# Numeric rows of two chunks moved between the last layer's looked-up rows

**Trace summary.** How to read it: one execution, slowest core, us unless ns; L and a number is a source line. 1 busy time by engine, 2 the same in 40 slices (tenths; PEclk the granted TensorE clock), 3 DMA queues, 4 the chain that set the end, 5 groups by cost and what they waited for, 6 DMA issues and landing times.

```text
span 414.1 us, 4579 instructions; the slowest of 8 cores (412.7 to 414.1 us)
## 1 busy us (share of the span) xinstructions
PE 380.1 (92%) x1806; PEld 321.7 (78%) x1806; DVE 331.6 (80%) x254; ACT 275.1 (66%) x240; POOL 53.3 (13%) x37
## 2 busy tenths in 40 slices
PE   0769589999989999999998999999999998899997
PEld 0547279987969998997886998989987766587886
DVE  2568778777797986888979698688778998798896
ACT  3566665655657675758866575875967885667774
POOL 3888860000000001001110000200000000000000
PEclk9998779999999999999998999999999999999999
DMA  8999999999999999999999999999999999999990
GB/s 227 314 335 333 329 327 348 342 346 335 334 344 330 348 350 337 344 348 333 322 330 346 346 348 337 347 345 337 346 319 341 337 348 327 342 344 345 344 305 26
DMA packets 18430, 135.45 MB, mean 327 GB/s; under 512 B 2421, under 2 KB 2822, under 8 KB 5990
## 3 DMA queue, kind: packets, MB, share of 16 engines
q1 hardware_dynamic: 17486, 134.19, 95.9%
q0 software_dynamic: 896, 0.92, 1.0%
q10 hardware_dynamic: 28, 0.05, 0.0%
HBM read 135.03 MB, written 0.13 MB: 326 GB/s over the span
## 4 chain that ended last, share of the span: by engine, by line
PE 56%; DMA 28%; DVE 8%; ACT 6%; issue 1%; SPq 0%; ACTq 0%; DVEq 0%
PE ps L643 53%; DMA raw<-stream 28%; DVE w_lo L564 6%; ACT w_hi L450 5%; PE ps L594 1%; DVE xT_hi L481 1%; DVE x L492 1%; PE ps L601 1%; ACT xT_hi L388 1%; ACT wfh L397 0%; PE ps L705 0%; PE ps L765 0%; PE ps L698 0%; PE ps L615 0%; DVE x L509 0%
## 5 line engine op out<-in xcount | busy, mean ns | idle before, releaser
L564 DVE TENSOR_TENSOR w_lo<-raw,w_hi 128x2624 fp32r<-128x2624 f32 (+11 forms) x163 | 291.8, 1828 | 70.2 <-ACT w_hi L450 67.4
L450 ACT CAST w_hi<-raw 128x2624 fp32r<-128x2624 f32 (+11 forms) x163 | 243.8, 1530 | 95.0 <-DMA raw<-stream 92.9
L643 PE MATMUL ps<-w_hi,xT_hi 128*128 128x438 f32 (+3 forms) x252 | 60.4, 374 | 1.1 <-ACT w_hi L450 1.1
L643 PE MATMUL ps<-w_lo,xT_hi 128*128 128x438 f32 (+3 forms) x252 | 58.4, 365 | 1.4 <-DVE w_lo L564 1.4
L643 PE MATMUL ps<-w_hi,x0T_hi 128*128 128x512 f32 (+4 forms) x194 | 57.2, 372 | 0.9 <-ACT w_hi L450 0.9
L643 PE MATMUL ps<-w_hi,xT_lo 128*128 128x438 f32 (+3 forms) x252 | 58.0, 364 | 0.0
L643 PE MATMUL ps<-w_hi,x0T_lo 128*128 128x512 f32 (+4 forms) x194 | 56.3, 367 | 0.0
L643 PE MATMUL ps<-w_lo,x0T_hi 128*128 128x512 f32 (+4 forms) x194 | 50.3, 371 | 1.7 <-DVE w_lo L564 1.7
L643 PEld LDWEIGHTS ps<-w_lo,xT_hi 128*128 128x128 f32 (+1 forms) x252 | 45.7, 188 | 6.2 <-DVE w_lo L564 3.6
L643 PEld LDWEIGHTS ps<-w_hi,xT_hi 128*128 128x128 f32 (+1 forms) x252 | 45.6, 192 | 6.1 <-issue 2.1
L643 PEld LDWEIGHTS ps<-w_hi,xT_lo 128*128 128x128 f32 (+1 forms) x252 | 47.0, 191 | 2.8
(11 more groups left out here) (73 smaller groups left out, 170.7 us busy)
## 6 DMA issues: line engine op xcount, KB each, us to landing
raw<-stream SPq DMA_DIRECT2D x60, 1312.0 KB
raw<-stream SPq DMA_DIRECT2D x27, 1024.0 KB
raw<-stream SPq DMA_DIRECT2D x6, 1313.0 KB
raw<-stream SPq DMA_DIRECT2D x4, 1280.0 KB
raw<-stream SPq DMA_DIRECT2D x8, 512.0 KB, 16.2
raw<-stream SPq DMA_DIRECT2D x3, 656.0 KB
raw<-stream SPq DMA_DIRECT2D x2, 867.0 KB
raw<-stream SPq DMA_DIRECT2D x4, 352.0 KB, 14.7
```

The source lines that it names most:

```text
L450: nc.scalar.copy(slot(w_hi, i, a, b), slot(raw, i, a, b)).then_inc(s_hi, 1)
L564: nc.vector.tensor_tensor(slot(w_lo, i, a, b), slot(raw, i, a, b), slot(w_hi, i, a, b), ALU.subtract).then_inc(s_lo, 1)
L643: return nc.tensor.matmul(ps[:, ph.bank0 + c, 0:n], st[where, pos, :], moving[where, a:a + n], start=start, stop=stop, skip_group_check=ph ...
```

**Starting point.**

| what | before |
|---|---|
| median of 3 runs | 415.49 us (414.45 to 415.7) |
| profiled execution, its own time | 416.57 us |
| span of its slowest core (core 2) | 414.1 us |
| PE / DVE / ACT busy, share of the span | 92% / 80% / 66% |
| weight stream | 134.19 MB, 95.9% of 16 engines' span |
| mean granted TensorE clock, by core | 0.971 to 0.988 |
| chain that ended last | PE 56%, DMA 28%, DVE 8%, ACT 6% |

**Task.**

```
u, it   = user_emb[user_input], item_emb[item_input]          # 64 each
num_vec = numeric_feats[:, :, None] * num_W[None] + num_b     # 13 x 64 = 832
cat_vec = cat_tables looked up, 26 x 64
x0 = concatenate([u, it, num_vec, cat_vec])                   # D = 2624
x = x0
for i in range(4):
    x = x0 * (x @ Wc[i] + bc[i]) + x                          # Wc[i]: 2624 x 2624
h = relu(x0 @ W0 + b0)                                        # 1024 wide
for i in range(3):
    h = relu(h @ Wh[i] + bh[i])
return sigmoid(concatenate([x, h]) @ Wf + bf)
```

**Patch.** N3, the numeric rows of the last cross layer, is split. Its first four chunks stay ahead of the last dense layer, in banks 0 to 3. The numeric rows of the other two, 512 columns each, become a phase N5 that uses banks 6 and 7 (free once the dense layers are read out) and stands in four tiles inside L3: two ahead of L3's tile 4, one ahead of tile 6, one ahead of tile 7. So L3's chunks 4 and 5 are opened by L3's tile 0, and their folded rows are added at tile 9 instead of in tile 0. H2a and H2b now follow one another between N3 and L3. The chunks are reordered (the two narrow ones are now 0 and 2), and L3's blocks with them; the sizes of L3's tiles, in their order, stay as they were, and so do the bytes. Copies and subtractions of the folded rows move with the tiles.

```diff
-CROSS_L3 = [512, 512, 352, 226, 512, 512]
+CROSS_L3 = [352, 512, 226, 512, 512, 512]
+N_EARLY = 4
...
-L3_BLOCKS = [(LAST[k:k + n], span) for span, sizes in (((0, 2), [2, 2, 2, 2]), ((4, 5), [4, 4]), ((5, 6), [4, 4]),
-                                                       ((2, 3), [4, 4]), ((3, 4), [6, 2]))
+L3_BLOCKS = [(LAST[k:k + n], span) for span, sizes in (((3, 5), [2, 2, 2, 2]), ((5, 6), [4, 4]), ((1, 2), [4, 4]),
+                                                       ((0, 1), [4, 4]), ((2, 3), [6, 2]))
...
-N3_BLOCKS = [(FULL_NUM[k:k + n], span) for n, span in ((3, (2, 4)), (2, (0, 2)), (2, (4, 6))) for k in range(0, 6, n)]
+N3_BLOCKS = [(FULL_NUM[k:k + 3], span) for span in ((2, 4), (0, 2)) for k in (0, 3)]
...
-    Phase("N3", ("w3t", 0), "num", CROSS_L3, 0, [[(NUM_ROWS[6], 6)]] + [slabs for slabs, _ in N3_BLOCKS], half=0,
-          spans=[span for _, span in N3_BLOCKS], closing={2, 5, 8}, cuts={2: 1, 5: 1, 8: 1}),
+    Phase("N3", ("w3t", 0), "num", CROSS_L3[:N_EARLY], 0, [[(NUM_ROWS[6], 6)]] + [slabs for slabs, _ in N3_BLOCKS], half=0,
+          spans=[span for _, span in N3_BLOCKS], closing={2, 4}, cuts={2: 1, 4: 1}),
+    Phase("N5", ("w3t", 0), "num", CROSS_L3[N_EARLY:], DENSE_BANK, [[(NUM_ROWS[6], 6)]] + NUM_PAIRS,
+          col0=sum(CROSS_L3[:N_EARLY]), half=0, cuts={3: 1}),
...
-INSIDE = {("L1", 7): "Mb", ("L2", 7): "H0b", ("N3", 2): "H1b", ("N3", 6): "H2a", ("N3", 7): "H2b"}
-ORDER = ["N0", "NM", "L0", "Ma", "L1", "H0a", "L2", "H1a", "N3", "L3"]
+INSIDE = {("L1", 7): "Mb", ("L2", 7): "H0b", ("N3", 2): "H1b"}
+N5_INSIDE = {("L3", 4): (0, 1), ("L3", 6): (2,), ("L3", 7): (3,)}
+ORDER = ["N0", "NM", "L0", "Ma", "L1", "H0a", "L2", "H1a", "N3", "H2a", "H2b", "L3"]
...
+        TILES += [(PH["N5"], _k) for _k in N5_INSIDE.get((_name, _t), ())]
...
-LOGIT_OUT = {("N3", 7): [6], ("L3", 2): [7], ("L3", 11): [0], ("L3", 12): [1], ("L3", 13): [4]}
-LOGIT_AT_END = [5, 2, 3]
-DENSE_LOGIT = ("L3", 6)
-FW_HEADS = {("NM", 1): ("N0", 0, 6), ("L0", 1): ("NM", 0, 2), ("N3", 5): ("N3", 2, 4), ("N3", 6): ("N3", 0, 2)}
...
-FW_PRODUCTS = {("L0", 13): [0, 1, 2, 3, 4, 5], ("N3", 8): [0, 1, 2, 3]}
-FW_LAST = ("L3", 0), 2
+LOGIT_OUT = {("L3", 0): [6], ("L3", 2): [7], ("L3", 11): [3], ("L3", 12): [4], ("L3", 13): [5]}
+LOGIT_AT_END = [1, 0, 2]
+DENSE_LOGIT = ("L3", 10)
+FW_HEADS = {("NM", 1): ("N0", 0, 6), ("L0", 1): ("NM", 0, 2), ("N3", 4): ("N3", 2, 4), ("H2b", 0): ("N3", 0, 2), ("L3", 8): ("N5", 0, 2)}
...
+FW_PRODUCTS = {("L0", 13): [0, 1, 2, 3, 4, 5], ("H2b", 1): [0, 1, 2, 3], ("L3", 9): [4, 5]}
...
                 for st in [st for st in operands(ph) if st is not None]:
                     for c in some:
                         pe.wait_ge(s_hi, piece_with(i, c, off))
-                        product(i, c, st, pos, w_hi[:, i % HEADS], off)
+                        opens_bank = (ph.name, t) == ("L3", 0) and c >= N_EARLY and st is operands(ph)[0]
+                        if opens_bank:
+                            pe.wait_ge(s_x_kept, c - X_KEPT[0] + 1)
+                        product(i, c, st, pos, w_hi[:, i % HEADS], off, start=opens_bank)
...
                 if num:
-                    pe.wait_ge(s_f, 2 if ph.name == "N3" else 1)
+                    pe.wait_ge(s_f, 2 if ph.name in ("N3", "N5") else 1)
+                    if opens and ph.name == "N5":
+                        pe.wait_ge(s_part, 2)
...
                     for n, some in enumerate(in_piece):
-                        if (at, n) == FW_LAST:
-                            fw_products("L3", [4, 5])
                         head_products(i, 0, some)
```

More of the change, by code:

```diff
@@ L169, in later @@
     return PLACES[PLACES.index(at) + n]
-SPLIT_AFTER = {("N0", 6): 1, ("Ma", 2): 1, ("L1", 1): 1, ("L2", 0): 0, ("L2", 2): 1, ("N3", 5): 1}
+SPLIT_AFTER = {("N0", 6): 1, ("Ma", 2): 1, ("L1", 1): 1, ("L2", 0): 0, ("L2", 2): 1, ("N3", 4): 1}
 SPLITS = {later(at, SPLIT_AFTER.get(at, 2)): groups for at, groups in TURNS.items()}
@@ L179 @@
 X_DONE = {"L0": 0, "L1": N_CROSS, "L2": 2 * N_CROSS}
-RELU_OUT = {("L1", 1): "Ma", ("L1", 8): "Mb", ("L2", 1): "H0a", ("L2", 8): "H0b", ("H1b", 0): "H1a", ("N3", 4): "H1b"}
+RELU_OUT = {("L1", 1): "Ma", ("L1", 8): "Mb", ("L2", 1): "H0a", ("L2", 8): "H0b", ("H1b", 0): "H1a", ("N3", 3): "H1b"}
 RELU_NO = {"Ma": 1, "Mb": 2, "H0a": 3, "H0b": 4, "H1a": 5, "H1b": 6}
 BANK_AFTER = {"Mb": 1, "H1b": 5, "H2a": 6}
-LOGIT_OUT = {("N3", 7): [6], ("L3", 2): [7], ("L3", 11): [0], ("L3", 12): [1], ("L3", 13): [4]}
-LOGIT_AT_END = [5, 2, 3]
-DENSE_LOGIT = ("L3", 6)
-FW_HEADS = {("NM", 1): ("N0", 0, 6), ("L0", 1): ("NM", 0, 2), ("N3", 5): ("N3", 2, 4), ("N3", 6): ("N3", 0, 2)}
-FW_RESTS = {("NM", 2): ("N0", 0, 6), ("L0", 1): ("NM", 0, 2), ("N3", 5): ("N3", 2, 4), ("N3", 6): ("N3", 0, 2)}
-FW_NO = {"N0": [1, 2, 3, 4, 5, 6], "NM": [7, 8], "N3": [11, 12, 9, 10, 13, 14]}
-FW_PRODUCTS = {("L0", 13): [0, 1, 2, 3, 4, 5], ("N3", 8): [0, 1, 2, 3]}
-FW_LAST = ("L3", 0), 2
+LOGIT_OUT = {("L3", 0): [6], ("L3", 2): [7], ("L3", 11): [3], ("L3", 12): [4], ("L3", 13): [5]}
+LOGIT_AT_END = [1, 0, 2]
+DENSE_LOGIT = ("L3", 10)
+FW_HEADS = {("NM", 1): ("N0", 0, 6), ("L0", 1): ("NM", 0, 2), ("N3", 4): ("N3", 2, 4), ("H2b", 0): ("N3", 0, 2), ("L3", 8): ("N5", 0, 2)}
+FW_RESTS = {("NM", 2): ("N0", 0, 6), ("L0", 1): ("NM", 0, 2), ("N3", 4): ("N3", 2, 4), ("H2b", 0): ("N3", 0, 2), ("L3", 8): ("N5", 0, 2)}
+FW_NO = {"N0": [1, 2, 3, 4, 5, 6], "NM": [7, 8], "N3": [11, 12, 9, 10], "N5": [13, 14]}
+FW_PRODUCTS = {("L0", 13): [0, 1, 2, 3, 4, 5], ("H2b", 1): [0, 1, 2, 3], ("L3", 9): [4, 5]}
 NUM_PE, NUM_OUT = ("N0", 1), ("N0", 3)
@@ L374, in fw_chunk @@
             ph = PH[name]
-            return ps[:, ph.bank0 + c, 0:ph.chunks[c]], (fw_dense if name == "NM" else fw_cross)[:, ph.at[c]:ph.at[c + 1]]
+            kept = (fw_dense if name == "NM" else fw_cross)[:, ph.col0 + ph.at[c]:ph.col0 + ph.at[c + 1]]
+            return ps[:, ph.bank0 + c, 0:ph.chunks[c]], kept
         @block.scalar
@@ L446, in _ @@
                 for n, (a, b) in enumerate(ph.splits(t)):
-                    if (at, n) == FW_LAST:
-                        fw_heads("N3", 4, 6)
                     act.wait_ge(*loaded(i, a))
@@ L505, in cross_logit @@
                 a, b = ph.at[c], ph.at[c + 1]
-                if c == 0:
+                if c == LOGIT_OUT[("L3", 11)][0]:
                     dve.wait_ge(s_x, 3 * N_CROSS)
@@ L560, in _ @@
                 for n, (a, b) in enumerate(ph.splits(t)):
-                    if (at, n) == FW_LAST:
-                        fw_rests("N3", 4, 6)
                     dve.wait_ge(s_hi, PIECES_BEFORE[i] + n + 1)
@@ L613, in fw_products @@
                     if name == "L3":
-                        pe.wait_ge(s_fw, FW_NO["N3"][c])
+                        pe.wait_ge(s_fw, (FW_NO["N3"] + FW_NO["N5"])[c])
                     nc.tensor.matmul(ps[:, c, 0:ph.chunks[c]], v[:], fw_cross[:, ph.at[c]:ph.at[c + 1]],
-                                     start=name == "L3", stop=False)
+                                     start=name == "L3" and c < N_EARLY, stop=False)
             def operands(ph):
```

**After the run.** Change in run time: +0.29%.

The change made the kernel slower: ratio 1.0029 to the kernel before, 95% interval 1.0017 to 1.0041. Over 13 executions its median is 416.2 us (415.22 to 417.84), over 16 of the kernel before 415.0 us.

The account below looks back on a forecast made before the run. The weight stream and TensorE were taken to share the lead, with the last landing unmoved. From 415.49 us, 0.7 us won at the end gave 414.8 us, range 412.6 to 416.6.

Parts of the forecast that it names:

- numeric tiles inside the last layer give TensorE slack: Inside the last layer, four numeric tiles (TensorE about 5.9 us, stream 10 us) give TensorE about 4 us of slack.
- with TensorE free, about 0.7 us could be won in the tail: At the end, closing and direct products finish about 0.7 us sooner: 0.9 us instead of 1.6 us after the last subtraction.
- TensorE sets the end before: In the kernel before, the chain of waits follows the weight stream to 356.7 us and stays on TensorE from 361.6 us.
- the stream's end does not move: Bytes stay the same; one straggling engine still moves data at 406 to 407 us, and the last split tile's cast waits.
- the fold of chunks 4 and 5 moves to a place with more distance: The fold, holding up the third piece of last-layer tile 0, moves to a place with more distance; no size given.
- the strongest way to the other side: VectorE takes the fold's subtractions shortly before its fullest stretch and ends 1.5 us later, at 417.0 us; slower 0.20.

**Why the prediction was wrong.**

**The main cause.** The change, forecast to gain 0.7 us, made the kernel slower (ratio 1.0029, interval 1.0017 to 1.0041; the mean end of its cores, the mean core, 1.09 ± 0.17 us later side by side). It moved work behind last-layer tile 7, into the last 30 us, where the slowest core had 0.9 us to spare. The fold is short here for reading the folded numeric rows of two chunks out of PSUM (two copies on ScalarE, two subtractions on VectorE). On the slowest core the chain from the cast of last-layer tile 7 (380.89 us) to the end held three new links: VectorE's part of the fold, 1.29 us; the fold's two products, 0.46 us; the dense logits' four products, 0.53 us. They sum to 2.28 us. The end came at 411.69 us. By the stream alone it could have come 4.88 us after the cast of the last split tile, at 405.43 + 4.88 = 410.31 us. So 1.38 us of the 2.28 us came out, and 0.9 us was the slack. On five of the eight cores all three links stand in the chain, and from that cast to the final sigmoid it lasts 30.8 us on each of them; on the other three VectorE's part is not in it, and 0.46 + 0.53 us of TensorE are. With that work taken out of the changed kernel, its numeric tiles left where they were, the mean core was back within 0.10 ± 0.16 us of the kernel before, and the tail, the distance from the last split tile's cast to the final sigmoid, was back at 5.09 us from 6.03 us (before: 5.05 us). What was left above the shortest distance, 4.88 us, stood on the two of six cores on which TensorE's clock had fallen ahead of the last layer; this smaller part stands under what stays open.

**Step: numeric tiles inside the last layer give TensorE slack.** Right as a mechanism on most cores, and worth nothing. The chain waits for the stream for 14 to 18 us between 363 and 383 us on five of eight cores. TensorE's busy time from 370 to 380 us fell on three of them (to 8.55, 9.07 and 9.58 us) and stayed at 10.00 us on the other five cores. Windows of core 2 before and then of core 7 after, where it fell most (length, PE busy and matmuls, PEld, DVE, ACT, POOL, clock, DMA share, GB/s):

```profile
370.00:380.00 10.00, 9.98 (x50) 8.12 (x49) 8.75 (x10) 6.83 (x9) 0.00 (x0) 1.00 1.00 344
```

```profile
370.00:380.00 10.00, 8.55 (x37) 6.05 (x35) 7.72 (x8) 6.21 (x6) 0.00 (x0) 1.00 1.01 347
```

But TensorE can't work ahead of the stream. Time in which it waits for a tile is not stored for the stretch behind the numeric tiles, and there it has the same matmuls against the same bytes as before, with the two folded products and the logits on top. The slack was also put somewhat too high: twelve matmuls of 512 columns took 2.78 us in the change, so the 28 of the numeric tiles cost an estimated 6.5 us, not 5.9, because the 0.202 us for each came from a stretch with narrower chunks in it.

**Step: with TensorE free, about 0.7 us could be won in the tail.** This term was mis-sized, and it was the whole of the forecast gain. The forecast supposed that after VectorE's last subtraction 0.9 us would do. The chain of core 1 before shows the tail when TensorE is waiting for the last split tile:

```profile
406.77 0.58 ACT w_hi L450
...
407.49 1.57 PE ps L643 x12
409.06 0.77 PE ps L765 x4
409.83 0.68 PE ps L643 x6
```

The twelve head products, four direct ones and six closing ones stand in line on TensorE, 1.57 + 0.77 + 0.68 = 3.02 us from 407.49 us; VectorE's last subtraction ends at 409.09 us, ahead of the closing ones. The floor of the tail is 4.88 us, and the kernel before stood at a mean of 5.05 us: 0.17 us were there to be won, not 0.7 us. With all of the added work taken out of the changed kernel it stood at 5.09 us, and nothing was gained.

**Step: TensorE sets the end before.** Only half right. In the page it was busy without a gap from 361 us on, and the chain followed it on the slowest core. Yet four of eight cores had a tail within 0.05 us of the floor (4.88 to 4.92 us), and in another profile of the same kernel five (4.87 to 4.88 us): by the last tile TensorE had caught up, and the stream as good as set the end (on two of the four the chain itself runs through its last landing). A gapless chain on TensorE and an end set by the stream were true at once, within 0.2 us, and only the tails of all cores showed the second.

**Step: the stream's end does not move.** Right. The bytes are the same, and the last split tile's cast started at a mean of 404.6 and 405.0 us in two profiles of the change, at 406.6 and 405.2 us in two of the kernel before.

**Step: the fold of chunks 4 and 5 moves to a place with more distance.** The reverse is true. Ahead of tile 0 it had 50 us behind it: cut from 512 to 8 columns there, the mean core of the kernel before did not move (-0.07 ± 0.11 us). At tile 8 it stands, on five of eight cores, between subtractions that TensorE waits for, and with the same cut the changed kernel was 0.55 ± 0.11 us behind the kernel before instead of 1.1 us (two sets of executions on two chips). It was named as the strongest way to the other side, but with VectorE alone and a chance of 0.20; the logits' products on TensorE, which the diff moves from tile 6 to tile 10, were not in the sum at all. This is the step that failed in its mechanism: the moved work was put at nothing, and on the slowest core 1.38 us of it came out. With all four numeric tiles ahead of tile 4 and the fold at tile 5, 0.85 ± 0.11 us still stayed, with the logits' products still at tile 10.

**What stays open.** In the kernel before, the fold's copies and subtractions executed once more at tile 8 cost 0.21 ± 0.21 us (0.37 us with each execution counted once), and together with two more products and the logits at tile 10 they cost 0.50 ± 0.21 us, with a tail of 5.80 us: most of the longer tail, but only half of the 1.1 us. The work is shown to be needed for the loss, not to be all of it in that order of tiles. On two cores of the change TensorE is the chain without a break from 347 us on; there the numeric tiles never made it wait, and with the fold cut to 8 columns two such cores still had tails of 6.20 and 6.82 us.

A second, smaller cost of the new order shows in the profiles and was not tried by a run of its own: a fall of TensorE's clock between 325 and 340 us, ahead of the last dense layer. In the six profiles of kernels with the new order of tiles 14 of 44 cores had it, in the five with the old order none of 34. In two profiles of the change the five cores with it reached the products just ahead of the last layer 1.5 us later than the other eleven (347.3 against 345.7 us) and had a mean tail of 6.37 us against 5.86 us. With all of the added work taken out, the two with it had 5.89 and 5.15 us and the four others 4.88 to 4.89 us. On these numbers it accounts for an estimated 0.16 us of the mean core (0.51 us on 5 of 16), and it is missing in the kernel before with the added work. Why the other cores differ in when they reach the last layer is open.

**What to carry to other kernels.**

Before moving work, read the distance from the last transfer's first use to the end on every core: if several cores stand at the same smallest value, the stream sets the end there, even where an engine looks fully busy up to it. Slack that a light tile gives in a streamed loop is gone once the engine has waited; what counts is the work that stands behind the last light tile, on all engines, and small things that the move drags along (here a read-out of 1.29 us, two products of 0.46 us and four of 0.53 us) are counted against the slack there. Look also at what the tiles left behind: here the change opened a gap on TensorE 80 us before the end, and on some cores the clock fell in it. Compare distances inside profiles, and the ends of many cores, where the effect is smaller than the spread of landings.

**What the runs showed of the hardware.**

The landing of the last split tile differs by up to 3.2 us between the cores within one execution of the same kernel: in the second profile of the kernel before the last split tile's cast started at 403.78 us on one core and at 406.96 us on another. In the first profile of before about one engine's worth of traffic goes on at 406 to 407 us on core 2, with a share of 0.07. The Trainium skill ("DMA: Bandwidth & Descriptors", section "Latency and other measured facts") says that engines 7 and 15 are usually slower than the others, and its best guess at the cause is one that only queues fed by software have. This stream runs on a hardware queue (134.19 MB under `hardware_dynamic` in the page of before). The share of one in sixteen agrees with a single late engine, but no row here shows which it was, or that it was only one.

TensorE's clock fell in the profile of the change on three cores, at a gap ahead of the last dense layer that the change had opened. Core 6 after, windows of 5 us (length, PE, PEld, DVE, ACT, POOL, clock, DMA share, GB/s):

```profile
325.00:330.00 5.00, 3.50 (x19) 2.55 (x17) 2.27 (x2) 4.93 (x7) 0.00 (x0) 1.00 0.97 337
330.00:335.00 5.00, 3.66 (x12) 3.27 (x13) 4.94 (x6) 1.81 (x3) 0.00 (x0) 0.56 1.01 351
335.00:340.00 5.00, 5.00 (x19) 3.82 (x18) 4.71 (x6) 5.00 (x8) 0.00 (x0) 0.76 0.99 355
```

The same core before, where the numeric tiles at this place had two blocks of rows and 2,048 columns instead of three and 2,592:

```profile
325.00:330.00 5.00, 5.00 (x28) 4.22 (x27) 3.75 (x4) 4.12 (x5) 0.00 (x0) 1.00 0.99 333
330.00:335.00 5.00, 3.94 (x18) 2.61 (x17) 4.94 (x5) 3.34 (x5) 0.00 (x0) 1.00 1.00 347
```

In the change TensorE was busy for 3.50 of 5 us, with two waits of 1.45 and 1.39 us for the cast and the subtractions of the numeric tile of three blocks of rows, and the granted clock of the next stretches was 0.56 and 0.76, means over 1.2 and 2.4 GHz. Core 7 was busy for only 2.31 us of the same first window and kept 1.00, so the same gap did not lower the clock everywhere. The Trainium skill ("TensorE: Matmul & The Clock Gate", section "What's actually happening") has this clock gate at half or full rate; the rows give means only, and agree with it as far as they go. In this profile the three cores did not end later than the others (411.5, 412.4 and 413.0 us of 411.5 to 413.5 us), as two of them had early landings (casts from 403.5 and 403.9 us); their tails (6.20, 6.66 and 6.13 us) are longer than the mean of the other five, 5.84 us.
